# A last batch with job tables of its own, three quarters of its output projection ahead of the last group, and denominators straight from the exponentials

## The edit

The last iteration gets tables of its own (`PE_LAST`, `ACT_LAST`, `DVE_LAST`, `A_LAST`); all four leaf products of batch B-2 now stand in it, which before came after it in part (tiles 0 and 1 had only their transposes inside). The denominators of the very last group are made by TensorE from the exponentials themselves, 16 matmuls in two halves, the first inside the iteration (`rows`) and the second after it; GpSimd adds nothing for that group, and for the group before it only the two pair sums, which TensorE adds up by 16 matmuls in place of 8. The output projection of the last batch is a sum over four groups: the part of the first three is begun for tiles 0 and 1 inside the iteration (`o_start`) and for tiles 2 and 3 after it, and only the last group's part (3 matmuls a tile) waits for the last normalised result. The end sequence is ordered anew on all engines. GpSimd makes the four shifts of the last layer norm, and VectorE builds the tree of the last two tiles, while GpSimd builds that of the first two.

```diff
-        END_LT_BANK = (None, None, bank[6], bank[7])
-        END_Y_BANK, END_DEN_BANK = (bank[0], bank[1], bank[2], bank[3]), bank[4]
+        END_O_BANK = (bank[0], bank[4], bank[2], bank[3])
+        END_T_BANK = (bank[1], bank[5], bank[6], bank[7])
+        END_DEN_BANK = bank[1]
...
+        PE_LAST = {
+            0: (("y", 2, 0),), 1: (("y", 2, 1),), 3: (("pv", 1, 7),), 5: (("max", 0, 1),), 8: (("lt", 2, 2),),
+            11: (("lt", 2, 3),), 13: (("pv", 0, 0), ("den", 1, 3),), 14: (("y", 2, 2),), 16: (("y", 2, 3),),
+            18: (("pv", 0, 1),), 20: (("o", 1, 0),), 22: (("o_rest", 1, 0),), 24: (("o", 1, 1),),
+            26: (("o_rest", 1, 1),), 27: (("max", 0, 2),), 28: (("o", 1, 2),), 30: (("o_rest", 1, 2),),
+            32: (("pv", 0, 2), ("den", 0, 0),), 34: (("o", 1, 3),), 36: (("rt", 1, 0), ("pv", 0, 3),),
+            38: (("o_rest", 1, 3),), 41: (("z", 1, 0),), 43: (("max", 0, 3), ("rt", 1, 1),), 45: (("den", 0, 1),),
+            47: (("pv", 0, 4),), 49: (("z", 1, 1),), 51: (("rt", 1, 2), ("pv", 0, 5),), 53: (("z", 1, 2),),
+            55: (("den", 0, 2),), 57: (("rt", 1, 3), ("pv", 0, 6),), 58: (("z", 1, 3),),
+            59: (("lt", 1, 0), ("rows", 0, 0), ("lt", 1, 1), ("y", 1, 0),),
+            61: (("o_start", 0, 0), ("o_start", 0, 1), ("lt", 1, 2), ("y", 1, 1),),
+            63: (("lt", 1, 3), ("y", 1, 2), ("y", 1, 3),),
+        }
...
+        ACT_LAST = {
+            9: (("max", 0, 1),), 11: (("lt", 2, 2),), 13: (("lt", 2, 3),), 14: (("den", 1, 3),), 16: (("hi", 1, 3),),
+            26: (("max", 0, 2),), 30: (("rstd", 1, 0),), 32: (("rn", 1, 0),), 34: (("den", 0, 0),),
+            35: (("rn", 1, 1),), 36: (("rt", 1, 0),), 40: (("hi", 0, 0),), 43: (("max", 0, 3),), 45: (("rt", 1, 1),),
+            46: (("rn", 1, 2),), 47: (("rstd", 1, 1),), 49: (("den", 0, 1),), 50: (("rt", 1, 2),),
+            51: (("sig", 1, 0), ("sig", 1, 1),), 53: (("sig", 1, 2), ("hi", 0, 1),),
+            55: (("rn", 1, 3), ("sig", 1, 3),), 57: (("rt", 1, 3), ("den", 0, 2),),
+            58: (("sig", 1, 4), ("lt", 1, 0), ("sig", 1, 5),),
+            59: (("hi", 0, 2), ("sig", 1, 6), ("sig", 1, 7), ("lt", 1, 1), ("lt", 1, 2),), 61: (("lt", 1, 3),),
+        }
+        DVE_LAST = {
+            2: (("y", 2, 0), ("y", 2, 1),), 10: (("lt", 2, 2),), 11: (("lt", 2, 3),), 14: (("norm", 1, 3),),
+            16: (("lo", 1, 3),), 17: (("y", 2, 2), ("y", 2, 3),), 22: (("o", 1, 0),), 26: (("o", 1, 1),),
+            27: (("stats", 1, 0),), 29: (("stats", 1, 1),), 30: (("o", 1, 2), ("stats", 1, 2),),
+            31: (("shift", 1, 0),), 32: (("norm", 0, 0),), 36: (("rt", 1, 0),), 38: (("o", 1, 3),),
+            39: (("lo", 0, 0),), 42: (("z", 1, 0), ("rt", 1, 1),), 43: (("stats", 1, 3),), 47: (("norm", 0, 1),),
+            51: (("z", 1, 1), ("shift", 1, 1), ("rt", 1, 2), ("lo", 0, 1), ("z", 1, 2),),
+            54: (("rt", 1, 3), ("norm", 0, 2), ("z", 1, 3), ("lt", 1, 0),), 56: (("lo", 0, 2),), 58: (("y", 1, 0),),
+            59: (("lt", 1, 1), ("lt", 1, 2), ("y", 1, 1),), 62: (("lt", 1, 3),), 63: (("y", 1, 2), ("y", 1, 3),),
+        }
+        A_LAST = (0, 2, 0, 2, 1, 1, 1, 1, 0, 1, 1, 1, 1, 0, 2, 0, 2, 0, 2, 2, 0, 1, 0, 1, 0, 2, 0, 2, 0, 2, 0, 1, 1, 0, 0, 2, 0, 0, 2, 2, 0, 0, 0, 0, 0, 0, 0, 0, 0, 0, 0, 0, 0, 0, 0, 0, 0, 0, 0, 0, 0, 0, 0, 0)
...
+        PLANS = {"full": (PE_JOBS, ACT_JOBS, DVE_JOBS, A_UNITS)}
+        PLANS["last"] = (PE_LAST, ACT_LAST, DVE_LAST, A_LAST)
...
+        SUM_LEFT_OUT = ((B - 1, GB - 2),)
+        def sum_left_out(b, c):
+            return isinstance(b, int) and (b, c) in SUM_LEFT_OUT
...
-            def denominators(b, c, dst=None, pairs=(1,)):
+            def denominators(dst, b, c):
                 g = GB * b + c
-                if dst is None:
-                    dst = take_bank("den", b, c)
+                pairs = (0, 1) if sum_left_out(b, c) else (1,)
...
+            def end_den_rows(rows):
+                if rows[0] == 0:
+                    pe.wait_ge(max_taken, RING + 16 * GB * B)
+                for j in rows:
+                    pe.wait_ge(exp_done, RING + 16 * (GB * B - 1) + 4 * j + 4)
+                    for i in range(HG):
+                        part = nc.tensor.matmul(END_DEN_BANK[DH * i:DH * (i + 1), :], ones[:, 0:DH],
+                                                prob[:, j, i * S:(i + 1) * S], start=j == 0, stop=j == NT - 1)
+                if rows[-1] == NT - 1:
+                    part.then_inc(den_done, 1)
+            def end_project_start(t):
+                if t == 0:
+                    pe.wait_ge(max_taken, RING + 16 * GB * B)
+                if t >= 2:
+                    pe.wait_ge(exp_done, RING + 16 * GB * B)
+                pe.wait_ge(aT_lo_ready, GB * B - 1)
+                project_part(END_O_BANK[t], B - 1, t, range(GB - 1))
...
-                    for kind, ago, n in jobs_at(PE_JOBS, at, back, has_next):
-                        side_jobs[kind](b - ago, n)
+                    for kind, ago, n in jobs_at(PLANS[plan][0], at, back, has_next):
+                        if kind == "pv":
+                            prob_v_pair(b - ago, n)
+                        elif kind == "rows":
+                            end_den_rows((0, 1))
+                        elif kind == "o_start":
+                            end_project_start(n)
+                        elif kind == "o_rest":
...
-            iteration(B - 1, 2, False)
+            iteration(B - 1, 2, False, plan="last")
             last = B - 1
+            end_den_rows((2, 3))
             prob_v_pair(last, 2 * GB - 1)
             for s in range(2):
-                kind, ago, n = last_taker[s]
+                kind, ago, n = last_taker["last"][s]
                 pe.wait_ge(*reader_of(kind, last - ago, n))
...
-            for t in range(2):
-                leaf_out(last - 1, t, END_Y_BANK[t])
-                end_transpose_lp(last - 1, t + 2, END_LT_BANK[t + 2])
-            pe.wait_ge(aT_lo_ready, GB * B - 1)
-            denominators(last, GB - 1, END_DEN_BANK, pairs=(0, 1))
-            for t in range(2, NT):
-                leaf_out(last - 1, t, END_Y_BANK[t])
-
-            def end_project(t):
-                if t == 0:
-                    pe.wait_ge(aT_lo_ready, GB * B)
-                    pe.wait_ge(out_ready, NT * (last - 1) + 2)
-                if t == 2:
-                    pe.wait_ge(out_ready, NT * last)
-                split_matmul(bank[t][:], lambda a, k: aT[a][:, k, t * P:(t + 1) * P],
-                             lambda m, k: wo[m][:, k, :], KC).then_inc(o_done, 1)
+            def end_project_rest(t):
+                pe.wait_ge(aT_lo_ready, GB * B)
+                project_part(END_O_BANK[t], last, t, (GB - 1,)).then_inc(o_done, 1)
             def end_transpose_rn(t):
...
-            end_project(0)
-            end_project(1)
+            def end_transpose_lp(t):
+                if t < 2:
+                    pe.wait_ge(tree_step, TREE_STEPS * last + TREE_LEVELS)
+                else:
+                    pe.wait_ge(end_tree_step, TREE_LEVELS)
+                transposes(END_T_BANK[t], lambda h: lp[:, t, h * P:(h + 1) * P], LC).then_inc(lt_done, 1)
+            def end_leaf_out(t):
+                pe.wait_ge(lpT_lo_ready, NT * last + t + 1)
+                split_matmul(END_O_BANK[t][:], lambda a, k: end_lpT[a][:, t, k * P:(k + 1) * P],
+                             lambda m, k: wy[m][:, k, :], LC).then_inc(y_done, 1)
+            end_project_start(2)
+            end_project_rest(0)
+            end_project_rest(1)
+            end_project_start(3)
+            end_project_rest(2)
             end_transpose_rn(0)
-            end_project(2)
-            end_transpose_rn(1)
-            end_route(0)
-            end_route(1)
-            end_project(3)
-            end_transpose_rn(2)
-            end_transpose_rn(3)
-            end_route(2)
-            end_route(3)
-            for h in range(PAIRS):
-                for t in (2 * h, 2 * h + 1):
-                    end_transpose_lp(last, t, bank[4 + t])
-                pe.wait_ge(z_taken, NT * last + 2 * h + 2)
-                for t in (2 * h, 2 * h + 1):
-                    end_leaf_out(last, t, bank[t])
+            end_project_rest(3)
+            for t in range(1, NT):
+                end_transpose_rn(t)
+                end_route(t - 1)
+            end_route(NT - 1)
+            end_transpose_lp(0)
+            end_transpose_lp(1)
+            pe.wait_ge(z_taken, NT * B)
+            end_leaf_out(0)
+            end_transpose_lp(2)
+            end_transpose_lp(3)
+            for t in range(1, NT):
+                end_leaf_out(t)
...
+            rstd1(last, None, 0)
             end_normalise(0)
+            rstd1(last, None, 1)
             end_evac_rt(0)
             end_normalise(1)
+            rstd1(last, None, 2)
             end_evac_rt(1)
             end_normalise(2)
-            for step in range(4):
-                sigmoid(last, 0, step)
```

(120 more changed lines are left out.)

110 lines of the change are left out of this document (48 added, 62 removed).

## The program it belongs to

```python
def attention(Q, K, V):                       # Q = layernorm(x), K = V = ctx_1024; per batch 512 x 512
    q, k, v = (Q @ Wq.T + bq, K @ Wk.T + bk, V @ Wv.T + bv)      # split in 16 heads of 32
    attn = softmax(einsum('bhqd,bhkd->bhqk', q, k) / sqrt(32))
    return einsum('bhqk,bhkd->bhqd', attn, v).merge_heads() @ Wo.T + bo

def ffn(x):
    gate = sigmoid((x @ Wq.T) @ routers.T)    # 255 nodes
    leaf_prob = product_of_branches(gate)     # 256 leaves, level by level
    return (leaf_prob @ leaf_values) @ Wout_w.T + Wout_b

x = x + tanh(g_xattn[0]) * attention(layernorm(x), ctx_1024, ctx_1024)
x = x + tanh(g_ffn[0]) * ffn(layernorm(x))
```

## The kernel as it stood

| what | value |
|---|---|
| time, median of 3 runs | 1006.42 us (1005.82 to 1006.43) |
| time of the profiled execution | 1005.0 us |
| its span in the profile | 1003.1 us |
| TensorE (PE) busy | 950.8 us, 95% |
| VectorE (DVE) busy | 624.2 us, 62% |
| GpSimd (POOL) busy | 581.2 us, 58% |
| ScalarE (ACT) busy | 528.9 us, 53% |
| mean granted TensorE clock | 0.985 of full speed |
| TensorE busy in the last three of 40 equal slices, tenths | 7, 8, 5 |

### Profiler output for the unedited kernel

One profiled execution on the slowest core, in us unless ns is written; L12 is line 12 of the kernel. 1 busy time (PEld: TensorE's weight loads), 2 busy tenths in 40 slices (PEclk: granted clock), 3 DMA queues, 4 the chain that ended last, 5 costly groups with the idle time before them and its releaser, 6 DMA issues.

```text
span 1003.1 us, 16082 instructions
## 1 busy us (share of the span) xinstructions
PE 950.8 (95%) x4828; PEld 634.8 (63%) x4828; DVE 624.2 (62%) x1068; ACT 528.9 (53%) x993; POOL 581.2 (58%) x257
## 2 busy tenths in 40 slices
PE   3999999999998989999999999999999999999785
PEld 2888888888874433556565665576566566665364
DVE  3644344444348667587777778777778777775342
ACT  4332232223311566477568558657748747757632
POOL 3432133123320578758966967868867867876802
PEclk9999999999999899999999999999999999999997
DMA  8685866788599243733554446446354463440011
GB/s 285 239 286 194 308 251 200 262 307 283 182 287 239 66 102 92 172 75 74 149 127 105 126 111 141 106 125 139 92 147 107 102 168 74 103 129 2 18 66 42
DMA packets 96434, 152.58 MB, mean 152 GB/s; under 512 B 8848, under 2 KB 26896, under 8 KB 96400
## 3 DMA queue, kind: packets, MB, share of 16 engines
q1 hardware_dynamic: 95376, 151.88, 53.9%
q10 hardware_dynamic: 1024, 0.26, 0.1%
HBM read 93.13 MB, written 58.72 MB: 151 GB/s over the span
## 4 chain that ended last, share of the span: by engine, by line
PE 82%; DMA 5%; DVE 4%; POOL 4%; ACT 3%; issue 2%; ACTq 0%; SPq 0%; POOLq 0%; DVEq 0%
PE bank L370 35%; PE bank L454 12%; PE bank L392 11%; PE bank L464 10%; PE bank L507 8%; DMA q_stack<-negmax 3%; PE bank L364 3%; PE bank L500 2%; DVE rowmax L861 2%; POOL pair_sum L1077 2%; ACT raw L696 1%; POOL pair_sum L1082 1%; DMA k_stack<-kT_split 1%; DMA x_in<-in_x 1%; POOL lp L1097 0%
## 5 line engine op out<-in xcount | busy, mean ns | idle before, releaser
L861 DVE TENSOR_REDUCE rowmax<-bank 128x1 f32<-128x512 f32 x512 | 333.4, 685 | 123.9 <-PE bank L392 122.3
L696 ACT ACTIVATE raw<-bank 128x512 f32<-128x512 f32 x512 | 291.8, 597 | 171.1 <-PE bank L454 159.1
L1077 POOL TENSOR_TENSOR pair_sum<-raw 128x2048 f32<-128x2048 f32 x64 | 294.0, 4595 | 150.8 <-ACT raw L696 92.4
L454 PE MATMUL bank<-q_stack,k_stack 97*128 97x512 f32 x512 | 219.4, 443 | 9.5 <-ACT raw L696 3.6
L392 PE MATMUL bank<-k_stack,q_stack 96*128 96x512 f32 x512 | 195.1, 421 | 5.3 <-DVE rowmax L861 2.6
L454 PEld LDWEIGHTS bank<-q_stack,k_stack 97*128 97x128 f32 x512 | 96.1, 191 | 117.3 <-ACT raw L696 48.5
L1082 POOL TENSOR_TENSOR pair_sum<-pair_sum 128x2048 f32<-128x2048 f32 x31 | 142.5, 4598 | 2.4
L1035 POOL TENSOR_TENSOR cT_lo<-c_in,cT_hi 128x512 fp32r<-128x512 f32 x32 | 42.4, 1357 | 148.7 <-ACT cT_hi L651 148.7
L464 PE MATMUL bank<-raw,v_sb 128*32 128x512 f32 x1024 | 125.7, 610 | 0.1
L392 PEld LDWEIGHTS bank<-k_stack,q_stack 96*128 96x128 f32 x512 | 97.9, 192 | 43.2 <-DVE rowmax L861 22.1
L464 PEld LDWEIGHTS bank<-raw,v_sb 128*32 128x32 f32 x1024 | 27.0, 110 | 60.1 <-issue 48.3
(11 more groups left out here) (128 smaller groups left out, 1601.1 us busy)
## 6 DMA issues: line engine op xcount, KB each, us to landing
q_stack<-qT_split SPq DMA_DIRECT2D x96, 256.0 KB, 4.1
k_stack<-kT_split SPq DMA_DIRECT2D x96, 256.0 KB, 6.4
x_in<-in_x SPq DMA_DIRECT2D x9, 1024.0 KB, 6.3
c_in<-in_ctxT SPq DMA_DIRECT2D x8, 1024.0 KB, 6.0
qT_split<-stage_hi SPq DMA_DIRECT2D x32, 256.0 KB, 5.5
qT_split<-stage_lo SPq DMA_DIRECT2D x32, 256.0 KB, 5.7
x_plus_bias<-x_in SPq DMA_DIRECT2D x8, 1024.0 KB, 6.2
kT_split<-stage_hi SPq DMA_DIRECT2D x32, 256.0 KB, 3.7
```

The costliest lines, as they stand in the source:

```text
L454: nc.tensor.matmul(bank_b[i % 2][:], k_stack[0:STACK + 1, c, i, j * P:(j + 1) * P], q_stack[0:STACK + 1, c, i, :], start=True, stop=True). ...
L696: nc.scalar.activation(prob[:, j, i * S:(i + 1) * S], bank_b[i % 2][:], ACT.Exp, scale=SCALE).then_inc(exp_done, 1)
L861: nc.vector.reduce_max(rowmax[:, c % 2, 4 * i + t:4 * i + t + 1], bank_a[t % 2][:], AX_X).then_inc(max_taken, 1)
L1077: nc.gpsimd.tensor_tensor(pair_sum[:, h, :], prob[:, 2 * h, :], prob[:, 2 * h + 1, :], ALU.add).then_inc(pair_ready, 1)
```

## Measured

New time over old: 0.9871, so faster.

The changed kernel takes 993.0 us (median of 4 runs, 989.62 to 995.78) against 1006.42 us for the kernel before; the ratio is 0.9871, 95% interval 0.9843 to 0.9899. The profiled execution is one of 989.62 us with a span of 987.5 us, the fastest of the four; a second profile of the same program, in a later job, has a median of 991.69 us beside it and the same picture.

The account below looks back on a forecast made before the run. Only the last 100 us change: TensorE nearly full in the last iteration, dependences ruling after it. 7.5 + 9.5 - 1 - 9.5, put at 6.5 to 8 us saved of 1006.4; predicted 999.0 us, 994.5 to 1003.5.

Parts of the forecast that it names:

- The last group's denominators: From the last pair sum to the last group's low part: 12.6 us shrink to an estimated 5, so 7.5 saved.
- From the last low part to the last routing result: Stretch from 960.05 to 985.43 us: 25.4 us become 16, three quarters of the projection going ahead; 9.5 saved.
- The cost in the last iteration: Added matmuls of about 12 us, against 2 to 3 us of idle TensorE: the iteration ends about 9.5 us later.
- The very end: The 17.7 us from 985.43 to 1003.1: late sigmoids, three leaf products after the tree; no gain, perhaps 1 us lost.
- the two terms: The last iteration's cost, about 9.5 us, and the stretch after the last routing result, perhaps 1 us lost.
- The other two terms: Savings of 7.5 us up to the last low part and 9.5 us from there to the last routing result.
- The forecast way to lose: ScalarE delays the second tree, transposes block TensorE, late sequence at lowered clock: 9 us back, 1009; chance of slower 0.03.

## Looking back

### Why the prediction was right in direction and 6 us short

**The main cause of the gain.** The change takes TensorE's idle time, and with it most of its time at the lower clock, out of the last 147 us. Measured from one event that both kernels have near 856 us, the rest took 146.6 us before and 132.2 after; TensorE was idle for 20.4 us of it before and for 9.4 after, and its busy time for slightly more work fell from 126.2 to 122.7 us because only 4.3 us in place of 17.1 were at the lower clock (1.2 GHz). These two make 14.5 us; the medians differ by 13.4. It is not one edit that does it. With the last batch's projection no longer begun ahead of the last group the kernel took 1000.86 us, with the old order of the end sequence 1003.01, with GpSimd's sums for the last two groups 1004.08, against 991.69 for the changed kernel beside them and 1005.33 for the kernel before. Each part undone alone gives back 9 to 12 of the 13.6 us. The parts are not additive: their three prices add up to 32.9 us, and all three undone together cost 19.1 (1010.79 us, in a second job in which the kernel before took 1005.33 us as in the first). What the traces show of it is that TensorE works in program order, so that one wait left open holds up what has been put behind it: without the part ahead it stood still for 3.7 us at the second tree, with scores and leaf products of the iteration still to do.

**The last group's denominators: right in size.** I put 7.5 us on doing without GpSimd's last sum. From the end of the last exponential to the end of the last group's low part (the last step before its projection) it took 15.4 us before and 7.4 after, 8.0 saved. One reason that I gave does not hold: I counted on half of the sixteen denominator matmuls being left. The records have sixteen there in both kernels; they took 3.14 us before, mostly at the lower clock, and 1.85 after. With GpSimd's sums put back for the last two groups 3.8 us returned in this stretch, and 4.1 more in the iteration, as two sums of 4.6 us each stood again ahead of the trees. That second effect, that a sum left out also frees GpSimd for the tree earlier, was not in my sum.

**From the last low part to the last routing result: right in size, by two causes of which I had named one.** I forecast 25.4 to 16 us; it came to 15.2. But I argued mostly with three quarters of the projection being off this path. The runs show two halves: with the new order and no part ahead the stretch was 20.4 us, and with the part ahead on top 15.2. With the part ahead in the old order it was 25.8, no shorter than before: there the fourth tile's projection stands behind two routings, and its norm behind a sigmoid; TensorE waited 7.3 us for the norms and ran for 13.7 us of the stretch at the lower clock. The beginning done ahead is worth something only once nothing else holds the tiles up.

**The cost in the last iteration: over-sized, the first failed step.** I let the iteration end 9.5 us later, for 12 us of added matmuls less 2 to 3 us of idle TensorE that they would fill. It ended 5.5 us later: from the common event to the end of the last exponential TensorE's busy time rose by 9.0 us (84.1 to 93.1), not by 12, and its idle time fell by 3.5 (4.0 to 0.5). Two errors: not all of the added work stands ahead of the last exponentials. The last two of the four leaf products (12 matmuls, 3.03 us) come behind TensorE's last score, and only 1.3 us of them ran before the last exponential ended, and the last product with V, which had run partly ahead of that end, now runs behind it. And the idle time was read from one window of ten us (8.41 busy of 10); with the windows beside it TensorE was idle for 3.9 us between 900 and 945 us. (My 12 us also do not come out of my 58 matmuls at 0.233 us, which make 13.5; at the 0.12 us of a denominator matmul, each of which leaves two records, it is 12.6.) That work put into idle time is free was tried by itself: in the kernel without the projection begun ahead, 18 matmuls of the same shape, with their sums thrown away, were put where it had been begun. The time stayed within the noise (1001.13 us, in another job, against 1000.86 without them), and the iteration was 1.6 us shorter with them, because they filled a wait for the tree in which TensorE had been busy for 1.28 of 5 us, and the clock stayed at its upper level behind it.

**The very end: wrong sign, the second failed step.** I expected 1 us of loss, as three leaf products would follow the tree at a lowered clock instead of two. From the last routing result on, the end took 15.9 us in place of 17.7 (16.9 in a second profile of the changed kernel). The three products, 18 matmuls, ran in 4.21 us (0.234 each; 4.81 in the second profile), where two had taken 5.47 (0.456 each), and they began 0.6 us sooner behind the routing. The first leaf product, 6 matmuls in 2.81 us (0.468 each), now runs beside the second tree, and it had the lower clock; before the other three the clock was up again, in the second profile only during them. I had carried the old rate over to work whose surroundings change. With the two terms put right, by 4.0 and 2.8 us, the forecast would have been 992, beside 993.0 measured; by the second profile it would be 993. The other two terms, off by 0.5 and 0.7 us, erred to the same side. The Trainium skill, "TensorE: Matmul & The Clock Gate", section "What's actually happening", gives the same two clock levels and holds recent activity to decide between them; the traces agree so far as in the last 147 us of both kernels all stretches at the lower clock lie within waits of TensorE or begin within 0.7 us behind one, or stand behind its last matmul.

**The forecast way to lose did not come.** ScalarE was feared to delay the second tree and block TensorE. In the changed kernel that tree ends at 944.54 and TensorE's beginnings of the projection end at 945.19, so that nothing is left of the wait. Without that filling the way is open: with the projection not begun ahead the same tree waited 5.0 us for ScalarE, and TensorE 3.7 us for the tree. With the projection, GpSimd's sums and the old end order all put back, and only the new tables, VectorE's tree and GpSimd's shifts left of the change, the kernel took 1010.79 us, slower than before by 5.5. So leaf products moved ahead on top of these waits are no gain.

**What stays open.** The medians of the kernels with a part undone lie 9.2 to 12.4 us above the changed kernel's, their traces from the common event on only 6.9 to 8.5, and there is one trace of each. The rest is in the parts ahead of it, where the programs do the same; those vary from run to run (the event lay between 855.3 and 861.0 us in eight profiles), and whether the remainder is chance was not tried. The waits and the clock can be told apart only in the traces, not by a run: without the part ahead 5.2 of the 6.9 us are idle time and 1.8 are busy time for the same number of matmuls, with the old order 5.6 and 2.3 of 7.9, and with GpSimd's sums all 8.5 are idle time, for 24 records less work. No run undid the new tables, VectorE's second tree or GpSimd's shifts by themselves, so that their own prices stay open.

### What to carry to other kernels

Where the busiest engine waits at the end of a program, count its idle time and its time at the lower clock from a fixed event on, in several small windows: that bounds what a new order can gain here, and work moved ahead is free only as far as it lands in such waits. Undo parts one at a time before believing in any of them: here each of three parts gave back two thirds or more of the whole gain, and what was left without all three was slower than the kernel before. The Trainium skill, "Perfetto Trace Analysis", section "Optimization Strategy", advises interleaving regimes with different limits; the whole change agrees (993.0 against 1006.42 us), and the run with little but the new tables (1010.79 us) shows that interleaving alone can cost.

### What the runs showed of the hardware

A wait of the same length does not always lower the clock. TensorE's wait of 2.3 us for the last low part was followed by 36 matmuls in 8.64 us (0.240 each) in the kernel without the projection begun ahead, and in 10.18 us in the one with the useless matmuls, with a stretch at 1.2 GHz from 962.4 to 965.8 us, though the instructions right around it are the same; the stretch at the lower clock that the first kernel had earlier, from 949.5 to 956.3, is missing in the second. So when a wait is filled, a lowered stretch may turn up at a later one; with one profile of each, that the one caused the other is not shown. Two profiles of one program differ too: in the changed kernel the stretch at the first leaf product of the end lasted 3.4 us in one and 6.8 in the other, and the end 15.9 and 16.9 us.

A wait for one small transfer can come with such a stretch too: with no projection ahead, in the third of the eight batches, far from all edits, TensorE waited 1.9 us for the transfer of the row maxima, and the clock was at 1.2 GHz from 533.0 to 536.5 us. In the same run a wait of 1.7 us for the transfer of another group's row maxima, at 452 us, had none. Four row-maxima conversions, one batch of work, were 82.5 us apart there (462.29 to 544.75) and 78.7 in the changed kernel (461.44 to 540.15). Such chance stretches may be a part of the spread between runs of one kernel (1001.64 to 1009.38 us in 25 runs of the kernel before); no run shows it.

On VectorE the seven steps of the second tree took 976.07 to 978.44, 2.4 us, and on GpSimd those of the first 971.24 to 974.79, 3.6 us, for the same sizes.
